# Cross-attention over eight batches: fillers of 128 rows, and more of them, behind the first peak chunks

**Profile.** One profiled execution on the slowest core, in us unless ns is written; L12 is line 12 of the kernel. 1 busy time (PEld: TensorE's weight loads), 2 busy tenths in 40 slices (PEclk: granted clock), 3 DMA queues, 4 the chain that ended last, 5 costly groups with the idle time before them and its releaser, 6 DMA issues.

```text
span 1125.7 us, 27315 instructions
## 1 busy us (share of the span) xinstructions
PE 1085.3 (96%) x10956; PEld 369.9 (33%) x10956; DVE 996.4 (89%) x1181; ACT 971.4 (86%) x1852; POOL 264.1 (23%) x445
## 2 busy tenths in 40 slices
PE   5989999999999999999999999999999999998995
PEld 2123333333323333333333333233333333332332
DVE  7989999999998999989999999989999999999901
ACT  3668899888997899888998889978998889988993
POOL 5001510153104510135101521045101351012000
PEclk8569999999999999999999999999999999999998
DMA  6860142102421033101422024210331012210000
GB/s 219 318 208 29 22 153 53 45 18 49 126 51 50 14 91 112 35 33 25 150 52 45 18 50 125 52 49 15 94 115 31 30 27 81 52 46 20 2 2 11
DMA packets 50088, 76.51 MB, mean 68 GB/s; under 512 B 8776, under 2 KB 42648, under 8 KB 49960
## 3 DMA queue, kind: packets, MB, share of 16 engines
q1 hardware_dynamic: 45824, 67.11, 21.8%
q0 software_dynamic: 3488, 7.16, 1.9%
q10 hardware_dynamic: 648, 0.47, 0.1%
HBM read 56.07 MB, written 2.10 MB: 52 GB/s over the span
## 4 chain that ended last, share of the span: by engine, by line
PE 85%; DVE 8%; issue 3%; ACT 2%; DMA 1%; POOL 0%; ACTq 0%; POOLq 0%; DVEq 0%
PE PO L698 37%; PE PX L690 19%; PE PM L615 19%; DVE peaks L1001 4%; PE PX L598 4%; DVE peaks L986 3%; PE PX L740 2%; PE PX L587 1%; ACT probs L926 1%; PE PX L719 1%; PE PX L609 1%; PE PM L642 0%; PE PX L730 0%; DVE q_part L319 0%; DMA pieces<-in_maskN 0%
## 5 line engine op out<-in xcount | busy, mean ns | idle before, releaser
L1001 DVE TENSOR_REDUCE peaks<-PM 128x2 f32<-128x802 f32 x992 | 924.6, 986 | 59.7 <-PE PM L615 51.8
L926 ACT ACTIVATE probs<-PX 128x512 f32<-128x512 f32 (+1 forms) x1664 | 886.6, 595 | 60.0 <-PE PX L690 53.2
L698 PE MATMUL PO<-probs,v_op 128*32 128x256 f32 x6656 | 517.3, 391 | 0.2
L615 PE MATMUL PM<-k_op,q_op 48*128 48x401 bf16 (+1 forms) x2048 | 365.1, 345 | 15.9 <-DVE peaks L1001 10.6
L690 PE MATMUL PX<-q_op,k_op 51*128 51x512 bf16 (+1 forms) x1664 | 349.0, 386 | 2.4 <-ACT probs L926 1.7
L698 PEld LDWEIGHTS PO<-probs,v_op 128*32 128x32 f32 x6656 | 138.9, 108 | 222.8 <-issue 155.4
L615 PEld LDWEIGHTS PM<-k_op,q_op 48*128 48x128 bf16 x2048 | 101.5, 94 | 260.1 <-DVE peaks L1001 112.0
L690 PEld LDWEIGHTS PX<-q_op,k_op 51*128 51x128 bf16 (+1 forms) x1664 | 115.2, 95 | 187.1 <-ACT probs L926 166.8
L1100 POOL TENSOR_TENSOR att<-oq_sb,recip 128x128 f32<-128x128 f32 x32 | 12.9, 402 | 425.4 <-DVE recip L1032 425.4
L1088 POOL DMA_DIRECT2D q_op<-max_rows x64 | 38.5, 603 | 97.5 <-DVE max_rows L1026 97.2
L376 POOL CAST max_part<-neg_max 128x16 bf16<-128x16 f32 x31 | 6.2, 199 | 232.0 <-DVE neg_max L992 232.0
(11 more groups left out here) (82 smaller groups left out, 353.9 us busy)
## 6 DMA issues: line engine op xcount, KB each, us to landing
pieces<-in_maskN SPq DMA_DIRECT2D x14, 800.5 KB, 8.2
ctxT_sb<-in_ctxT SPq DMA_DIRECT2D x24, 400.0 KB, 6.0
maskT_sb<-in_maskT SPq DMA_DIRECT2D x8, 896.0 KB, 6.6
mask_sb<-in_maskN POOLq DMA_DIRECT2D x8, 800.5 KB, 6.4
mask_sb<-in_maskN SPq DMA_DIRECT2D x8, 800.5 KB, 4.4
maskT_sb<-in_maskT SPq DMA_DIRECT2D x8, 640.0 KB
k_op<-k_part SPq DMA_DIRECT2D x62, 75.0 KB
ctxT_sb<-in_ctxT SPq DMA_DIRECT2D x8, 401.0 KB, 7.6
```

What stands on the lines that cost most here:

```text
L615: return nc.tensor.matmul(out, lhsT=q_op[p][TILE * u:TILE * u + PAD, col:col + P], rhs=k_op[p][TILE * u:TILE * u + PAD, s0:s0 + w], start= ...
L698: last = nc.tensor.matmul(PO[32 * j:32 * j + VW, 0:L], lhsT=v_op[p][0:n, st, j % 2, w:w + VW], rhs=probs[0:n, ring, j, a:a + L], start=st ...
L926: nc.scalar.activation(probs[0:n, (ST * p + st) % PRING, half * 2 + u, :], PX[use % 3][0:n, :], ACT.Exp).then_inc(px_taken, 1)
L1001: nc.vector.tensor_reduce(peaks[:, pair % 2, :, g, lt, c], PM[mod][:, :, 0:MB + 1], axis=AX.X, op=ALU.max)\
```

**Old kernel.**

| what | value |
|---|---|
| median of 3 runs | 1127.25 us (1126.64 to 1127.59) |
| the profiled execution's own time | 1127.59 us |
| its span in the profile | 1125.7 us |
| TensorE (PE) busy | 1085.3 us, 96% |
| VectorE (DVE) busy | 996.4 us, 89% |
| ScalarE (ACT) busy | 971.4 us, 86% |
| GpSimd (POOL) busy | 264.1 us, 23% |
| share of PE in the chain that ended last | 85% |
| the fillers of 48 rows by 512 columns | 32, 20.2 us in all, from 23.7 to 51.4 us |

**Reference program.**

```python
x: (8, 256, 256)   ctx: (8, 1601, 256)   mask: (8, 1, 256, 1601), here all zero
KVH, GROUPS, HD = 8, 4, 8          # 32 query heads, 8 key/value heads
q = x @ Wq + bq;  k = ctx @ Wk + bk;  v = ctx @ Wv + bv
scores = einsum('bkgld,bksd->bkgls', q, k) / sqrt(HD) + mask
attn = softmax(scores, axis=-1)
o = einsum('bkgls,bksd->bkgld', attn, v) -> (b, 256, 256)
x = o @ Wo + bo + x
out = (x - mean) * rsqrt(var + 1e-6) * gamma + beta
```

**Patch.** The filler multiplies `q_part`, the bf16 parts of q on all 128 partitions, instead of the first 48 rows of `q_op[0]`. Its columns (512) and its target are the same. Behind each of the last eight first chunks (k from 24) there are two fillers instead of one, and two stand ahead of each of the eight lead chunks, where there was none: 56 fillers instead of 32.

```diff
             def keep_clock(k):
 
-                nc.tensor.matmul(PO[:], lhsT=q_op[0][0:PAD, 0:P], rhs=q_op[0][0:PAD, 0:HALF], start=True, stop=True)
+                nc.tensor.matmul(PO[:], lhsT=q_part[:, 0, 0:P], rhs=q_part[:, 0, :], start=True, stop=True)
 
             def first_part(with_mask):
                 for k in range(MCH):
                     first_chunk(k, with_mask)
                     keep_clock(k)
+                    if k >= 3 * MCH // 4:
+                        keep_clock(k)
                 for k in range(FIRST_LEAD):
                     use = MCH + k
+                    keep_clock(k)
+                    keep_clock(k)
                     if k == FIRST_TURN:
                         turn_max(0, use % 2, use)
                     peak_chunk(0, 1, k, use % 2, use, with_mask)
```

**Effect.** Run time stayed within half a per cent, up by 0.27%.

| what | before | changed |
|---|---|---|
| median of 13 runs | 1127.32 us (1126.63 to 1128.95) | 1130.25 us (1129.63 to 1131.92) |
| ratio | 1 | 1.0027 (95% interval 1.0020 to 1.0034) |
| span of the profiled execution | 1125.7 us | 1128.0 us |
| its own time | 1127.59 us | 1130.08 us |
| mean PEclk | 0.97 | 0.978 |

What follows compares the result with a forecast made beforehand. Behind the first chunks VectorE, not TensorE, was taken to set the end, with 23 to 67 us staying with VectorE and transfers. 1127.25 - 2.4 (0.70 + 0.89 + about 0.8) gave about 1125.0 us, range 1123.3 to 1128.4.

Steps and rivals of the forecast that it cites:

- the cost of the wider filler: First chunks at 1.2 GHz: pair and one full-row filler need about 0.7 us against VectorE's 0.90 us, so it costs nothing.
- when the clock rises: 128-row fillers bring TensorE from 1.2 to 2.4 GHz inside the first chunks; the doubled filler then fits in 0.90 us.
- the 1.1 us that was forecast: First chunks with two fillers at the low clock: about 1.1 us each, costing 8 x 0.2 = 1.6 us in eight.
- the gain: Between about 67 and 75 us VectorE's gaps of 0.70 and 0.89 us go, halved products about 0.8 more: 2.4 us.
- this doubt: No filler runs from 60 to 69 us; if the clock falls there again, the gain is under 1 us.
- The slower side: Clock rises late or never; doubled fillers delay turned maxima and all behind by 2.5 us: 1129.8 us; chance of slower 0.15.

**Why the prediction was wrong.**

**The cause of the outcome.** The changed kernel takes 1130.25 us where it took 1127.32, because a filler over all 128 rows makes a first chunk longer on TensorE than on VectorE: 0.99 us against 0.90 us, at the 1.2 GHz level. With the filler widened to 128 rows and nothing else changed, the 32 first reductions took 31.66 us instead of 28.86 us and the kernel 1130.02 us, a loss as large as the whole change's. With the same source tile but 64 rows they took 28.86 us and the kernel 1127.03 us. With 384 instead of 512 columns in the changed kernel's single fillers the pace was 0.90 us again and the time 1127.92 us. In the changed kernel itself the first reductions took 3.11 us longer, about 2.15 us of it in the 25 at 0.99 us and the rest behind the doubled fillers, as long as the clock was low. The number of fillers can cost as much: with 56 fillers of 48 rows the clock stayed low, a doubled chunk took 1.18 us and the kernel 1130.5 us.

**The step that failed first: the cost of the wider filler.** The prediction put pair and filler at about 0.7 us, from a filler that starts 0.31 us behind its pair and adds 0.40 us, and concluded that the full-row form "costs nothing". Those numbers were of the 48-row form. Its weights were loaded at 29.52 us, with those of the pair (29.51 us). The 128-row form had its weights loaded 0.34 us after the end of the pair's load, and the next pair's behind the filler. So the filler started 0.45 us behind its pair and the next pair 0.53 us behind the filler. The margin to VectorE was only 0.2 us by the prediction's own sum. It was less: with two 48-row fillers a chunk a round took 1.18 us, the second filler 0.42 us of it, so that a pair and one such filler come to about 0.76 us, by an estimate from these numbers. Two exposed weight loads of about 0.1 us each then took the 128-row form to 0.99 us, past VectorE's 0.90 us. The Trainium skill, "TensorE: Matmul & The Clock Gate", section "Part 3: Packing small matmuls — row/col tiling", says that weights are loaded ahead of running matmuls where the rows do not conflict or the array's background buffer takes them. The traces here show both an early and a late load: the 48-row filler shares rows with the first product of the pair and its load did not wait, the 128-row filler's waited 0.34 us. So disjoint rows are not needed for the early load.

**The second step: when the clock rises.** It was expected up inside the first chunks, from the full rows alone. With one 128-row filler a chunk the granted clock stayed at 0.50 through all 32 chunks; with two 48-row fillers it stayed there too. Of the kernels measured, only those with two fillers of 128 rows a chunk reached the high level among the first chunks, the changed one at 50 us, behind two doubled chunks. These chunks took 1.42 us at the low clock, not the 1.1 us that was forecast, which added about 1 us; from then on the chunks kept 0.90 us. In all the first reductions ended 2.97 us later.

**The third step: the gain.** It was placed in the stretch up to 75 us, where VectorE waited 0.70 and 0.89 us for TensorE at the low clock. That stretch was the right one, but the clock was not high in it: the last filler starts at 62.9 us, TensorE was busy only 0.74 us from 65 to 66 us and 0.91 us from 66 to 67 us, and at about 67.1 us (a granted clock of 0.57 from 67 to 68 us) the clock fell, just ahead of a wait of 1.26 us for ScalarE. It stayed low until 77.4 us. Both gaps remained. The Trainium skill, "TensorE: Matmul & The Clock Gate", section "HAM oscillation — how this bites in real kernels", describes a loop in which waits of 3 to 5 us for transfers bring the clock down again and again. Here it fell without such a wait: in the changed kernel behind thinner work alone, and with fillers in slot 0 (the scores of the first pair) but not in the pauses, behind pauses of only 1.27 and 1.29 us. The prediction named this doubt and gave it too little. Its size was tested: with the fillers shortened in the first chunks, fillers in slot 0 and both pauses of TensorE filled, the clock stayed at 1.00, VectorE ran 18 reductions from 68.50 us on without a gap, and the time was 1126.41 us, 1.5 us below the 1127.92 us without the added fillers (1.2 us when each is held against the kernel before measured beside it, 2.2 us between the two traced executions). The forecast gain of 2.4 us is above all three; as they also hold what the added fillers cost, the gain of the clock by itself was not measured. Against the kernel before nothing clear was won, with a ratio of 0.9994 (0.9984 to 1.0003). Fillers in slot 0 without filled pauses made it worse, 1132.93 us (1130.80 to 1135.38).

**What held.** VectorE set the pace before; TensorE bounds the kernel behind this stretch, so that a delay of the first chunks reaches the end: 2.97 us at the last first reduction, 2.29 us behind the wait for ScalarE, 2.3 us in the span. Part was given back at the first scores: the first score product took 0.38 us at the high clock instead of 0.63, and ScalarE no longer waited 0.19 us for a mask transfer. The slower side was told as 1129.8 us, by fillers that delay the turned maxima. The size was near, but that was partly luck: its ground, doubled fillers under a clock that rises late, is the smaller part, about 1 of the 3.11 us, and the single 128-row filler brings the same loss without any doubled one.

**What stays open.** Which condition lets the weights of a 64-row product be loaded ahead and not those of a 128-row one was not isolated. Shared rows alone do not make a load wait: the second of two 128-row fillers shares all rows with the first, and both were loaded within 0.13 us. The late loads stand between the pair, two products side by side, and a filler over the whole array, in both directions; whether it is the passage from the one to the other that costs, no run tells apart. Why the clock moves when it does is open too. The changed kernel's 13 runs spread over 2.3 us and go with the clock: the six with a mean granted clock of 0.977 or 0.978 took 1129.63 to 1130.18 us, the seven with 0.975 or 0.976 took 1130.25 to 1131.92 us. The traced execution, 1130.08 us, is of the first group.

**What to carry to other kernels.**

That an engine has idle time does not make a filler on it free. Take the filler's cost as the start-to-start time in its new shape, with its weight load and that of the product behind it, and hold it against the engine that sets the pace. Here a margin of less than 0.2 us in 0.9 us was gone by going from 48 to 128 rows. And a raised clock is worth only what the stretch that waits for TensorE gets of it: look first for the pauses and the thinner work between the rise of the clock and that stretch, since the clock can be back down before it pays. Filling them held the clock here, and brought the kernel to 1126.41 us, no clear gain over the kernel before.

**What the runs showed of the hardware.**

- A 512-column bf16 product on 64 rows or fewer behind a pair on rows 0 to 47 and 64 to 111 had its weights loaded with the pair's (30.25 us beside 30.23); one on 128 rows had them loaded only 0.34 us after the end of that load. A second 128-row filler behind the first added about 0.43 us to a chunk at the low clock, (48.40 - 46.98) - 0.99, so the exposed loads come between the pair and a 128-row filler and not between two such fillers.
- From 50 to 55 us TensorE was busy 5.00 of 5 us with 48-row products, two fillers a chunk, and the granted clock was 0.50; with 128-row fillers in the same places it was 0.99.
- With fillers in slot 0, pauses of 1.27 and 1.29 us were followed by a fall of the clock from 1.00 to 0.50 (near 59 and 73 us). In the changed kernel a pause of 1.37 us that began near 56 us was not, and the fall near 67 us came ahead of its next pause.
- The same first part brought the clock up at 50.1 us in one traced execution (a mean of 0.99 from 50 to 55 us) and at 52.6 us in another (0.74).
